# Scores of query tile 0 row-tiled, with K and Q projected side by side in each attention step

## The diff under test

The scores of query tile 0 become the first chunks of a step: two 64-row products side by side for each of the three terms, like the other tiles, into columns 256 to 383 of the two banks whose columns 0 to 255 take query tile 1. The zero-padded keys and GpSimd's work on them go. TensorE projects K and Q one after the other, then does the first two groups of transposes, which it did between and behind the two projections. VectorE's V eviction moves behind the last mask, ScalarE's exponentials run without a break, and of the four V projections of the first step two move to the second.

```diff
@@ -80,7 +80,7 @@
     ZSLOTS = NP + 1
-    QI_OF = (1, 3, 2, 0)
+    QI_OF = (0, 1, 3, 2)
     NORMS = [(0, 0), (0, 2), (0, 1), (0, 3), (1, 0), (1, 2), (1, 1), (1, 3), (2, 0), (2, 2), (2, 1), (2, 3)]
...
@@ -249,7 +244,8 @@
         ZT = banks[7]
         Q_BANK = SCORE[0]
         K_BANK = SCORE[1]
-        CHUNK_BANK = [SCORE[0], SCORE[1], SCORE[2], SCORE[3], PT[0], PT[1], SCORE[2], SCORE[2]]
+        CHUNK_BANK = [SCORE[0], SCORE[1], SCORE[0], SCORE[1], SCORE[2], SCORE[3], PT[0], PT[1]]
+        FIRST_AT = 2 * P
         T_BANK = [PT[0], PT[1], SCORE[2], SCORE[3], PT[0], PT[1]]
         T_BANK_LAST = [PT[0], PT[1], PT[0], PT[1], PT[0], PT[1]]
...
@@ -373,15 +363,6 @@
             add_bo(0)
             add_bo(2)
-            def first_keys(count, par):
-
-                pool.wait_ge(kq_ready, count)
-                for k0, k in ((k0_hi, k_hi), (k0_lo, k_lo)):
-                    pool.tensor_tensor(k0[:, par, :].rearrange("p (h t) -> p h t", h=2),
-                                       k[:, par:par + 1, 0:P].broadcast_to([P, 2, P]),
-                                       head_rows[:].rearrange("p (h a) -> p h a", a=1).broadcast_to([P, 2, P]),
-                                       ALU.mult).then_inc(k0_ready, 1)
-
             def divide(g, p, half):
                 pool.wait_ge(rec_ready, g * 2 + (half + 1))
@@ -397,14 +378,10 @@
                     add_bo(1 if g == 3 else 3)
                 divide(g, p, 0)
                 divide(g, p, 1)
-                if g < G - 1:
-                    first_keys(g * 2 + 3, (p + 1) % 2)
                 norm = norm_work(g)
                 if norm and norm[2] == 0:
                     rstd(norm[0])
-            pool.wait_ge(head_rows_ready, 2)
-            first_keys(1, 0)
             walk(step)
             rstd(norm_of(2, 1))
             rstd(norm_of(2, 3))
@@ -534,20 +511,18 @@
                 nxt, par = (p + 1) % NP, (p + 1) % 2
                 if g >= 2:
                     evac_pt(*before(b, p, 2), 5)
-                for s in range(6):
+                for s in range(CPP):
                     exp_chunk(g, p, s)
+                    if g < 2 and s == 4:
+                        qk_high(g * 2 + 3, k_hi, par, C_BK + nxt, K_BANK)
+                        qk_high(g * 2 + 4, q_hi, par, C_BQ + nxt, Q_BANK)
                 if g >= 2:
                     evac_z(*before(b, p, 2))
                 if g in (4, 8):
                     act.wait_ge(xin_ready, 2 + g // 4)
                     high(1 if g == 4 else 3)
-                if g == 0:
-                    qk_high(g * 2 + 3, k_hi, par, C_BK + nxt, K_BANK)
-                    qk_high(g * 2 + 4, q_hi, par, C_BQ + nxt, Q_BANK)
-                exp_chunk(g, p, 6)
-                exp_chunk(g, p, 7)
-                if 0 < g < G - 1:
+                if 1 < g < G - 1:
                     qk_high(g * 2 + 3, k_hi, par, C_BK + nxt, K_BANK)
                     qk_high(g * 2 + 4, q_hi, par, C_BQ + nxt, Q_BANK)
                 if g >= 1:
@@ -703,8 +678,9 @@
                 g = b * NP + p
                 qi, h = QI_OF[s // 2], s % 2
                 w = P * (qi + 1)
-                dve.wait_ge(s_full, g * CPP + s + 1)
-                src = CHUNK_BANK[s][:, 0:w] if qi > 0 else CHUNK_BANK[s][:, h * P:(h + 1) * P]
+                dve.wait_ge(s_full, g * CPP + (s + 3 if qi == 0 else s + 1))
+                at = FIRST_AT if qi == 0 else 0
+                src = CHUNK_BANK[s][:, at:at + w]
                 dve.tensor_tensor_reduce(prob[:, p % 2, h, Q_AT[qi]:Q_AT[qi] + w], src,
                                          mask[:, S - w:S], -SCALE, BIG, ALU.add, ALU.min,
                                          neg_max[:, p % 2, s:s + 1]).then_inc(s_masked, 1)
@@ -742,22 +718,20 @@
                 if g in (4, 8):
                     dve.wait_ge(xin_full, 2 + g // 4)
                     x_affine(1 if g == 4 else 3, ZT).then_inc(xin_ready, 1)
-                for s in range(6):
+                for s in range(CPP - 1):
                     mask_max(b, p, s)
+                reciprocals(g, p % 2, 0)
+                mask_max(b, p, CPP - 1)
                 if g == 0:
                     residual(0, 1)
-                reciprocals(g, p % 2, 0)
                 if g >= 2 and has_v(g - 1):
                     evac_v(v_place(g - 1)[1], v_place(g - 1)[0], g)
-                mask_max(b, p, 6)
-                mask_max(b, p, 7)
-                if g == 0:
-                    evac_v(0, 0, 0)
-                    evac_first_v(0)
+                if g < 2:
                     qk_low(g * 2 + 3, k_lo, k_hi, par, C_BK + nxt, K_BANK)
                     qk_low(g * 2 + 4, q_lo, q_hi, par, C_BQ + nxt, Q_BANK)
-                    evac_v(2, 0, 1)
-                    evac_first_v(1)
+                    evac_v(2 * g, 0, g)
+                    evac_first_v(g)
+                if g == 0:
                     dve.wait_ge(resid_done, B)
                 norm = norm_work(g)
                 if norm:
@@ -934,19 +908,14 @@
                 qi = QI_OF[s // 2]
                 w = P * (qi + 1)
                 q = slice(qi * P, (qi + 1) * P)
+                at = FIRST_AT if qi == 0 else 0
                 for n, (a, c) in enumerate(((q_lo, k_hi), (q_hi, k_lo), (q_hi, k_hi))):
                     for h in range(2):
                         rows = slice(h * DH, (h + 1) * DH)
-                        ins = pe.matmul(CHUNK_BANK[s + h][:, 0:w], a[rows, p % 2, q], c[rows, p % 2, 0:w],
+                        ins = pe.matmul(CHUNK_BANK[s + h][:, at:at + w], a[rows, p % 2, q], c[rows, p % 2, 0:w],
                                         start=(n == 0), stop=(n == 2))
                         if n == 2:
                             ins.then_inc(s_full, 1)
-
-            def first_scores(p):
-
-                q = slice(0, P)
-                split_matmul(CHUNK_BANK[6][:, 0:2 * P], q_hi[:, p % 2, q], q_lo[:, p % 2, q],
-                             k0_hi[:, p % 2, :], k0_lo[:, p % 2, :]).then_inc(s_full, 2)
             def transposes(b, p, k):
@@ -991,16 +960,17 @@
                 pe.wait_ge(kq_ready, g * 2 + 2)
                 scores(p, 0)
+                scores(p, 2)
                 if g == 1:
                     pe.wait_ge(s_masked, CPP)
                 if g >= 2:
                     for e in range(2):
                         pe.wait_ge(pt_evac[e], (g - 2) * 3 + 2)
-                scores(p, 2)
+                scores(p, 4)
                 if g >= 2:
                     for e in range(2):
                         pe.wait_ge(pt_evac[e], (g - 2) * 3 + 3)
-                scores(p, 4)
+                scores(p, 6)
                 if g == 2:
                     pe.wait_ge(v_first_read, 2)
@@ -1013,20 +983,14 @@
                 if g == 0:
                     back(0, 1)
-                    pe.wait_ge(s_masked, 2)
+                pe.wait_ge(s_masked, g * CPP + 4)
+                if g < G - 1:
                     project_qk(nb, nxt, 1, K_BANK)
-                pe.wait_ge(k0_ready, g * 2 + 2)
-                pe.wait_ge(s_masked, g * CPP + 4)
-                first_scores(p)
-                if 0 < g < G - 1:
-                    project_qk(nb, nxt, 1, K_BANK)
-                if g >= 1:
-                    pe.wait_ge(s_masked, g * CPP + 5)
-                    transposes(*before(b, p, 1), 0)
-                if g < G - 1:
                     project_qk(nb, nxt, 0, Q_BANK)
                 if g >= 1:
-                    pe.wait_ge(s_masked, g * CPP + 6)
+                    pe.wait_ge(s_masked, g * CPP + 7)
+                    transposes(*before(b, p, 1), 0)
+                    pe.wait_ge(s_masked, g * CPP + CPP)
                     transposes(*before(b, p, 1), 1)
                 if g == 0:
                     pe.wait_ge(resid_done, B)
@@ -1034,23 +998,25 @@
                 if has_v(g):
                     if p == 5:
                         pe.wait_ge(xcur_in, (b + 2) * 32)
-                    if g == 0:
-                        project_v(0, 0).then_inc(misc_full, 1)
-                        project_v(1, 0, ZT).then_inc(v_first_full, 1)
-                        pe.wait_ge(misc_free, 1)
-                        project_v(2, 0).then_inc(misc_full, 1)
-                        pe.wait_ge(v_first_read, 1)
-                        project_v(3, 0, ZT).then_inc(v_first_full, 1)
+                    if g < 2:
+                        if g == 1:
+                            pe.wait_ge(misc_free, 1)
+                        project_v(2 * g, 0).then_inc(misc_full, 1)
+                        if g == 1:
+                            pe.wait_ge(v_first_read, 1)
+                        project_v(2 * g + 1, 0, ZT).then_inc(v_first_full, 1)
                     else:
                         pe.wait_ge(misc_free, g + 1)
                         project_v(v_place(g)[1], v_place(g)[0]).then_inc(misc_full, 1)
                 if g >= 1:
-                    pe.wait_ge(s_masked, g * CPP + CPP)
                     transposes(*before(b, p, 1), 2)
```

(11 more changed lines are left out.)

## The computation

```python
def block(x):                                # x: [4, 512, 128] float32
    x = x + 0.5 * ffn(layernorm(x))          # dense + residual, 8 experts by position, next dense, gelu
    x = x + attn(layernorm(x))
    x = x + 0.5 * ffn(layernorm(x))
    return x

def attn(x):                                 # 16 heads of 64, causal
    x = layernorm(x) * ln_w + ln_b
    q, k, v = (einsum('bsd,hde->bshe', x, W) + bias for each of Q, K, V)
    scores = where(causal, einsum('bqhe,bkhe->bhqk', q, k) / 8, -inf)
    z = einsum('bhqk,bkhe->bqhe', softmax(scores), v)
    return einsum('bqhe,hed->bqd', z, W_o) + b_o
```

## The kernel as it stood

| | us |
|---|---|
| median of 3 runs | 431.05 |
| lowest, highest | 430.79, 431.19 |
| the profiled execution: its own time | 430.87 |
| the profiled execution: its span | 429.1 |
| TensorE (PE) busy | 404.1 (94%) |
| VectorE (DVE) busy | 312.9 (73%) |
| ScalarE (ACT) busy | 299.4 (70%) |
| GpSimd (POOL) busy | 245.8 (57%) |

### One profiled run, no edit

One profiled execution on the slowest core, in us unless ns is written; L12 is line 12 of the kernel. 1 busy time (PEld: TensorE's weight loads), 2 busy tenths in 40 slices (PEclk: granted clock), 3 DMA queues, 4 the chain that ended last, 5 costly groups with the idle time before them and its releaser, 6 DMA issues.

```text
span 429.1 us, 8184 instructions
## 1 busy us (share of the span) xinstructions
PE 404.1 (94%) x2769; PEld 307.8 (72%) x2769; DVE 312.9 (73%) x1008; ACT 299.4 (70%) x818; POOL 245.8 (57%) x363
## 2 busy tenths in 40 slices
PE   0999997999999999999999999999999989999996
PEld 0787865676767778766768876777777757779783
DVE  5676488988998866998885588788776998554211
ACT  2576676788878865877885678888776778823562
POOL 4263328686887744867766666777753878511000
PEclk9999998999999999999999999999999999999999
DMA  8961520001000000010000001000000000001511
GB/s 247 272 189 49 164 82 2 2 2 50 2 0 2 2 1 2 2 50 2 1 2 2 2 0 51 2 0 2 2 1 2 0 2 2 0 2 50 147 50 50
DMA packets 24085, 15.96 MB, mean 37 GB/s; under 512 B 7086, under 2 KB 20844, under 8 KB 24044
## 3 DMA queue, kind: packets, MB, share of 16 engines
q1 hardware_dynamic: 23936, 15.40, 12.4%
q10 hardware_dynamic: 108, 0.03, 0.0%
HBM read 12.29 MB, written 1.05 MB: 31 GB/s over the span
## 4 chain that ended last, share of the span: by engine, by line
PE 74%; DVE 16%; ACT 6%; POOL 1%; DMA 1%; issue 0%; DVEq 0%; ACTq 0%
PE bank L975 15%; PE bank L940 11%; PE bank L959 10%; PE bank L984 7%; PE bank L858 7%; PE bank L869 6%; PE bank L812 5%; ACT prob L516 4%; PE bank L814 4%; PE bank L813 4%; PE bank L819 3%; DVE probT L724 3%; DVE x_norm L602 2%; DVE prob L708 2%; DVE k_lo L645 2%; DVE q_lo L645 2%
## 5 line engine op out<-in xcount | busy, mean ns | idle before, releaser
L391 POOL TENSOR_TENSOR prob<-prob,row_rec 128x256 f32<-128x256 f32 (+3 forms) x256 | 176.6, 726 | 97.8 <-DVE row_rec L715 97.8
L516 ACT ACTIVATE prob<-prob,neg_max 128x256 f32<-128x256 f32 (+3 forms) x256 | 140.7, 551 | 52.4 <-DVE neg_max L708 52.4
L708 DVE CUSTOM_DVE_ANT_0 prob<-bank,mask 128x256 f32<-128x256 f32 (+3 forms) x256 | 110.2, 486 | 12.3 <-PE bank L814 9.3
L959 PE MATMUL bank<-ident,prob 128*128 128x128 f32 x640 | 87.5, 275 | 1.8 <-DVE probT L724 1.6
L959 PEld LDWEIGHTS bank<-ident,prob 128*128 128x128 f32 x640 | 75.7, 141 | 16.1 <-DVE probT L724 3.4
L975 PE MATMUL bank<-probT,v_sb 128*64 128x256 f32 (+3 forms) x512 | 76.0, 439 | 0.0
L724 DVE COPY probT<-bank 128x512 f32<-128x512 f32 (+1 forms) x96 | 56.4, 596 | 22.0 <-PE bank L959 21.9
L975 PEld LDWEIGHTS bank<-probT,v_sb 128*64 128x64 f32 x512 | 33.9, 136 | 42.8 <-issue 38.2
L526 ACT COPY probT<-bank 128x512 f32<-128x512 f32 (+1 forms) x96 | 48.8, 512 | 21.2 <-PE bank L959 19.6
L516 ACT ACTIVATION_READ_ACCUMULATOR prob<-prob,neg_max 128x1 f32 x256 | 47.9, 187 | 0.0
L940 PE MATMUL bank<-k_hi,q_lo 64*128 64x256 f32 (+2 forms) x192 | 36.0, 371 | 4.8 <-DVE q_lo L645 4.4
(11 more groups left out here) (79 smaller groups left out, 639.6 us busy)
## 6 DMA issues: line engine op xcount, KB each, us to landing
w_sb<-in_L_ffn_w SPq DMA_DIRECT2D x32, 256.0 KB, 3.7
x_res<-in_L_attn_resid_stream SPq DMA_DIRECT2D x4, 256.0 KB, 4.3
xcur_hi<-xT_hi SPq DMA_DIRECT2D x4, 256.0 KB, 2.2
xcur_lo<-xT_lo SPq DMA_DIRECT2D x4, 256.0 KB, 2.4
out_x<-x_res SPq DMA_DIRECT2D x4, 256.0 KB, 2.5
probT<-in_L_attn_W_q SPq DMA_DIRECT2D x1, 512.0 KB, 6.5
probT<-in_L_attn_W_k SPq DMA_DIRECT2D x1, 512.0 KB, 7.8
probT<-in_L_attn_W_v SPq DMA_DIRECT2D x1, 512.0 KB, 5.5
```

What stands on the lines that cost most here:

```text
L391: pool.tensor_tensor(chunk, chunk, row_rec[:, p % 2, s:s + 1].broadcast_to([P, P * (qi + 1)]), ALU.mult).then_inc(prob_ready, 1)
L516: act.activation(chunk, chunk, ACT.Exp, bias=neg_max[:, p % 2, s:s + 1], scale=-1.0, accum_out=row_sum[:, p % 2, s:s + 1]).then_inc(exp_do ...
L708: dve.tensor_tensor_reduce(prob[:, p % 2, h, Q_AT[qi]:Q_AT[qi] + w], src, mask[:, S - w:S], -SCALE, BIG, ALU.add, ALU.min, neg_max[:, p % ...
L959: ins = pe.transpose(bank[:, at + (qi - key) * P:at + (qi - key + 1) * P], prob[:, p % 2, h, Q_AT[qi] + key * P:Q_AT[qi] + (key + 1) * P], ...
```

## Expected

TensorE was taken to set the pace from the second batch of attention steps on, VectorE the end of layernorm steps. Sum: 431.05 - 0.9 (TensorE) - 1.6 (layernorm steps) = 428.5 us, range 425.0 to 433.5.

## Measured

The kernel now needs 1.7% less time.

The kernel after takes 423.73 us (median of 4 runs, 423.28 to 424.01) where the kernel before takes 431.12 us in the same session (430.79 to 431.62): a ratio of 0.983, 95% interval 0.981 to 0.984, or 7.4 us less. The span of the profiled execution falls from 429.1 to 421.5 us.

The account below looks back on a forecast made before the run.

Parts of the forecast that it names:

- the layernorm term: In about eight steps with a layernorm stage, VectorE masks without waiting for the product with V: 0.2 us off each, 1.6 us.
- The wait behind the 0.2 us: VectorE's wait for tile 0's scores before masking, 0.32 us in an ordinary step; 0.2 us off per layernorm step was taken.
- The TensorE term: In some 18 TensorE-bound steps, three 64-row pairs (0.18 to 0.36 us) replace tile 0's 0.55 us product: 0.05 us each, 0.9 us.
- the restart of 0.2 us: Part of tile 0's 0.55 us on TensorE, some 0.2 us after the product with V; the K projection inherits it.
- The way to the other side: 128-column products do not overlap in pairs: six take 0.66 us, 0.3 us lost in 26 steps, 437 us; slower given 0.23.
- GpSimd's key copies lie off the path: GpSimd's copies of keys for tile 0 were held not to bound the time; no gain was counted for them.

## Afterwards

### Why the prediction was wrong

The direction was right; the size was not: 2.5 us were forecast, 7.4 us came, below the range of 425.0 to 433.5.

**The main cause of the outcome.** Most of the gain comes from GpSimd's order of work. By the change its 512-wide divisions of the probabilities, 1.04 us each, no longer run while VectorE does the layernorm. Held back for the layernorm in the kernel before, with nothing else changed, they gave 423.19 us against 430.73 (ratio 0.983, the same as the change's). Put back beside the layernorm in the kernel after, with the same work, they brought 431.14 us; some 3 us of that loss fell in the second and third of the 32 steps, where TensorE's clock fell too. In the kernel after, the nine steps with a layernorm stage behind the first two gave 7.15 us; with the divisions held back in the kernel before, the same nine gave 7.5. In the kernel after, the first two steps gave 1.66 us more, a step near the end took 0.40 us back, and in the execution that was profiled the steps began 0.75 us later. That both ways end at the same ratio is in part chance.

**The step that failed** is the layernorm term: the forecast let VectorE mask the scores earlier and took 0.2 us off for it in each of about eight steps, 1.6 us in all. It took the 2.58 us of four normalizes for VectorE's own work. Only about 1.1 us of that is: four normalizes with no division beside them took 1.11 us. The rest was queueing: two of the four took 1.16 and 1.08 us, each ending 0.08 us after the 1.04 us GpSimd division beside it. After the change the four take 1.52 us, counted like the 2.58, and all but one of the steps concerned fall to the 8.89 us of TensorE or below. The nine steps with a statistics or normalize stage gave 7.15 us where the term had 1.6. The trace of before held the evidence: one line with the same operation and shape had durations from 332 to 1157 ns, and GpSimd worked in just those stretches; the forecast read only the sum of four.

The Trainium skill, "SBUF — State Buffer", section "Who interferes with whom", states it as a rule: VectorE in a mode that uses two ports (it names `tensor_scalar` among the operations that can) and GpSimd share a pair of ports as an exclusive lock, and the second one to issue "fully blocks". The traces agree for the divisions: with the long ones put back, normalizes took 1.06, 1.08 and 0.44 us beside divisions of 1.04, 1.04 and 0.40 us, and the one ahead of them took 0.31. A statistics step shows it on a far smaller operation: the first `tensor_scalar` on 128x4 values took 0.65 us before, beside a 1.04 us division, and 0.17 us after. By that rule the change's new chunk order, laid against what VectorE does at that time, would have pointed to the gain. The two statistics operations, before and then after:

```profile
172.49 0.65 DVE L585 TENSOR_SCALAR st_var<-mean_var 128x4 f32<-128x4 f32 x1
```

```profile
168.88 0.17 DVE L560 TENSOR_SCALAR st_var<-mean_var 128x4 f32<-128x4 f32 x1
```

Neither every GpSimd instruction nor every operation of VectorE shows it. In the kernel before, ahead of the attention steps, four normalizes of the same shape took 0.34 us each while a GpSimd instruction, a power of 128x8 values, ran for 1.64 us; there the "fully blocks" of the Trainium skill is not borne out, and the measurement decides. VectorE's batch-norm statistics, which also go from SBUF (the on-chip memory) to SBUF, took 0.27 to 0.29 us beside a 1.04 us division, as long as elsewhere. Both are seen in the kernel before:

```profile
L594 DVE TENSOR_SCALAR x_norm<-x_res,mean_var,st_rstd x4: 341/342/345, 7.1 to 7.8; 128x128 f32<-128x128 f32 x4
L353 POOL TENSOR_TENSOR st_rstd<-st_var,half_pow x2: 1643/1645/1647, 5.3 to 6.9; 128x8 f32<-128x8 f32 x2
...
L579 DVE BATCH_NORM_STATS2 stats<-x_res x4: 274/274/289, 171.2 to 171.8; 128x6 f32<-128x128 f32 x4
```

**The wait behind the 0.2 us** was that of VectorE's masks of tile 0 for scores that stood behind the product with V. It exists, but it is smaller than 0.2 us. With the long divisions put back, steps with normalizes take 9.66 us under the new order and 9.86 under the old one, but VectorE's idle time ahead of those masks differs by only 0.08 us. With the divisions out of the way the old order reaches 8.89 us as well, so in the kernel after this part adds nothing.

**The TensorE term**, 0.05 us for cheaper scores of tile 0 in each of 18 steps, measured zero: 8.89 us per step before and after. The six row-tiled products cost 0.33 us, the end of the estimate (0.18 to 0.36) at which half the columns save nearly nothing, and the restart of 0.2 us moved to the K projection as forecast.

**The way to the other side**, narrow products that do not overlap in pairs and so a slower kernel at 437 us, did not occur: pairs of products 128 columns wide start 0.11 us apart, so the two heads do overlap. Its sum was also off: 26 steps at 0.3 us on top of 431.05 us are 438.9 us without the layernorm gain, and 437 only with it. But the products are dear in another place: row-tiled in the old position, between the product with V and the K projection, they lengthened each step bound by TensorE by 0.13 us, for a second restart. That run took 430.36 us against 430.73, since the second of the 32 steps gained 2.66 us.

**"GpSimd's key copies lie off the path"** was wrong in the second step (step 1), where TensorE waited 2.99 us for them and then worked at half its clock. With tile 0 row-tiled in its old place and no copies that step fell from 11.27 to 8.61 us. In the kernel after, with more V projections in the same step and a wait of 2.1 us for VectorE, steps 0 and 1 together gain 1.66 us.

### What to carry to other kernels

Ahead of pricing a VectorE operation, look at the spread of its durations, not the mean: the same operation and shape at 0.33 and at 1.16 us is a wait that no engine's idle time shows. When a change reorders GpSimd's work, list which VectorE operations its long instructions will now meet, and which they will leave; here it was the `tensor_scalar` operations from SBUF to SBUF that grew beside GpSimd's divisions. Long GpSimd instructions with slack can be held back by one wait until VectorE's critical stretch is over; here that alone was worth as much as the whole change.

### What the runs showed of the hardware

- A VectorE instruction that waits for GpSimd is recorded as busy: with the long divisions held back, and nothing else changed, VectorE's busy time fell from 312.9 to 303.1 us with the same 1008 instructions.
- The first product over all 128 rows behind 64-row products side by side took 0.43 us, where it took 0.24 us behind others over 128 rows; behind the product with V, whose weights are 64 columns wide, it took 0.43 us too.
- Halving the width of a row-tiled pair from 256 to 128 columns shortened its pace from 0.12 only to 0.11 us.
- After TensorE's wait of 2.99 us in the kernel before, the granted clock fell to its lower level, 1.2 GHz, as the table of stretches shows (PE and PEld busy, then VectorE, ScalarE and GpSimd, then the granted clock as a share of full speed):

```profile
68.00:70.00 2.00, 1.72 (x9) 1.44 (x10) 1.05 (x8) 1.45 (x8) 2.00 (x4) 0.82 0.00 0
70.00:72.00 2.00, 2.00 (x8) 1.60 (x7) 1.93 (x10) 0.81 (x4) 1.37 (x2) 0.50 0.01 4
72.00:74.00 2.00, 2.00 (x14) 1.82 (x13) 1.66 (x4) 1.21 (x2) 1.85 (x3) 0.83 0.00 0
```

  Products of 512 columns came 0.43 us apart there, against 0.23 at full clock.
